# Feed-forward: down product one slot later, residual added right behind the second gate-and-up product

### What is the reference?

```python
def fp4_quant_dequant(x):                      # blocks of 16 along the last dim
    xb = x.reshape(shape[:-1] + (shape[-1] // 16, 16))
    scale = jnp.maximum(jnp.max(jnp.abs(xb), axis=-1, keepdims=True) / 6.0, 1e-12)
    xn = xb / scale
    idx = jnp.searchsorted(_MID, jnp.abs(xn))
    q = _GRID[idx] * jnp.sign(xn) * scale
    return q.reshape(shape)

def fp4_linear(x, w):
    return jnp.einsum('bsk,nk->bsn', fp4_quant_dequant(x), fp4_quant_dequant(w))

def _L0_ffn_ref(x, w_gate, w_up, w_down):      # H, I = 256, 704
    gate = fp4_linear(x, w_gate)
    y = fp4_linear(x, w_up)
    h = jax.nn.silu(gate) * y
    return fp4_linear(h, w_down)

x = x + _L0_attn_a_ref(_layernorm(x), ...)
x = x + _L0_ffn_ref(_layernorm(x), w_gate, w_up, w_down)
x = x + _L0_attn_b_ref(_layernorm(x), ...)
x = x + _L0_ffn_ref(_layernorm(x), w_gate, w_up, w_down)
```

### What was edited?

The down product moves from slot t + 3 to slot t + 4 of its tile and stands between the two gate-and-up products; the transposes of h stay in slot t + 3, behind the second of them. ScalarE copies the transposed h behind the second silu (in odd slots behind the magnitudes of z too). VectorE adds the residual right behind the slot's second product of gate and up: in even slots that is ahead of the rounding of h, in odd slots ahead of the block maxima of h. Stores and loads of the residual follow by a slot. No operation is added or removed.

```diff
--- before.py
+++ after.py
@@ -1040,12 +1040,12 @@
 
         def run(eng, slot):
 
-            for t in range(4):
+            for t in range(6):
                 slot(t, t % 2, t // 2)
-            with eng.Fori(2, pairs - 3) as i:
+            with eng.Fori(3, pairs - 3) as i:
                 for c in range(2):
                     slot(2 * i + c, c, i)
-            for t in range(2 * (pairs - 3), NTOK + 3):
+            for t in range(2 * (pairs - 3), NTOK + 4):
                 slot(t, t % 2, t // 2)
 
         def tile_in(t):
@@ -1077,12 +1077,12 @@
                 load_pair(i + 1)
 
             def slot(t, c, i):
-                if tile_in(t - 3):
-                    sp.wait_ge(added, t - 2)
+                if tile_in(t - 4):
+                    sp.wait_ge(added, t - 3)
                     sp.sem_inc(dma_gate, 1)
-                    sp.dma_start(dst_tile[t - 3, :, :], x_out[:, 1 - c, :]).then_inc(stored[1 - c], 16)
-                    if tile_in(t - 1):
-                        sp.dma_start(x_res[:, 1 - c, :], src_tile[t - 1, :, :]).then_inc(res_loaded[1 - c], 16)
+                    sp.dma_start(dst_tile[t - 4, :, :], x_out[:, c, :]).then_inc(stored[c], 16)
+                    if tile_in(t - 2):
+                        sp.dma_start(x_res[:, c, :], src_tile[t - 2, :, :]).then_inc(res_loaded[c], 16)
                 if c == 1 and pair_in(i + 3):
                     sp.wait_ge(z_done, i + 3)
                     sp.sem_inc(dma_gate, 1)
@@ -1238,10 +1238,10 @@
                         h_add(i - 1)
                     if tile_in(t):
                         h_product(t, c, i, 1)
+                    if tile_in(t - 4):
+                        add_down(t - 4, c, i - 2)
                     if pair_in(i - 1):
                         h_round(i - 1)
-                    if tile_in(t - 3):
-                        add_down(t - 3, 1, i - 2)
                     if pair_in(i + 2):
                         z_norm_stats(i + 2)
                 else:
@@ -1251,9 +1251,10 @@
                         z_divide(i + 2)
                     if tile_in(t):
                         h_product(t, c, i, 1)
+                    if tile_in(t - 4):
+                        add_down(t - 4, c, i - 2)
+                    if tile_in(t):
                         h_magnitude(i)
-                    if tile_in(t - 3):
-                        add_down(t - 3, 0, i - 1)
 
             run(dve, slot)
 
@@ -1305,12 +1306,12 @@
                     h_abs(i - 1)
                 if c == 1 and pair_in(i + 2):
                     z_apply(i + 2)
-                if tile_in(t - 3):
-                    h_copy(t - 3)
                 if tile_in(t):
                     silu(t, 1)
                 if c == 1 and pair_in(i + 2):
                     z_abs(i + 2)
+                if tile_in(t - 3):
+                    h_copy(t - 3)
                 if pair_in(i + 1):
                     z_copy(i + 1, c)
 
@@ -1362,12 +1363,12 @@
             def slot(t, c, i):
                 if tile_in(t):
                     gate_up(t, c, 0)
-                if tile_in(t - 3):
-                    turn_h(t - 3, 1 - c)
+                if tile_in(t - 4):
+                    down(t - 4)
                 if tile_in(t):
                     gate_up(t, c, 1)
                 if tile_in(t - 3):
-                    down(t - 3)
+                    turn_h(t - 3, 1 - c)
                 if pair_in(i + 1):
                     turn_z(i + 1, c)
```

### What did one profiled run look like?

How to read it: one execution, slowest core, us unless ns; L and a number is a source line. 1 busy time by engine, 2 the same in 40 slices (tenths; PEclk the granted TensorE clock), 3 DMA queues, 4 the chain that set the end, 5 groups by cost and what they waited for, 6 DMA issues and landing times. The chain is left out here.

```text
span 4062.6 us, 97872 instructions
## 1 busy us (share of the span) xinstructions
PE 3628.4 (89%) x29218; PEld 2386.0 (59%) x29218; DVE 3235.7 (80%) x9034; ACT 2181.8 (54%) x4615; POOL 919.5 (23%) x955
## 2 busy tenths in 40 slices
PE   4888888888988799999599999999999998899998
PEld 2455555555555566666366666666666666566666
DVE  7788888888887687876488878888888887777786
ACT  3566665665665333333376666666666665333333
POOL 3333333333331112221111111111111110121211
PEclk8999999999999899999799999999999999899999
DMA  4445344435333111111533333333223331111111
GB/s 95 83 93 101 74 90 100 81 77 109 80 75 66 37 44 41 44 41 39 145 70 69 71 67 71 59 59 64 59 59 71 70 63 36 32 46 42 43 44 36
DMA packets 268227, 268.89 MB, mean 66 GB/s; under 512 B 23760, under 2 KB 257104, under 8 KB 267856
## 3 DMA queue, kind: packets, MB, share of 16 engines
q1 hardware_dynamic: 257616, 247.62, 28.3%
q10 hardware_dynamic: 10240, 16.79, 1.7%
HBM read 163.65 MB, written 83.89 MB: 61 GB/s over the span
## 5 line engine op out<-in xcount | busy, mean ns | idle before, releaser
L597 DVE CUSTOM_DVE_ANT_0 b_biased<-b_s_ps,b_table 128x512 f32<-128x512 f32 x1024 | 692.4, 684 | 193.9 <-PE b_s_ps L851 179.7
L745 ACT ACTIVATE b_probs<-b_t_ps 128x512 f32<-128x512 f32 x1024 | 610.3, 596 | 428.0 <-PE b_t_ps L861 428.0
L861 PE MATMUL b_t_ps<-b_flip,b_shifted 128*128 128x128 f32 x4096 | 635.7, 279 | 0.7 <-DVE b_shifted L608 0.4
L861 PEld LDWEIGHTS b_t_ps<-b_flip,b_shifted 128*128 128x128 f32 x4096 | 528.6, 144 | 119.1 <-DVE b_shifted L608 18.6
L745 ACT ACTIVATE a_probs<-a_t_ps 128x128 f32<-128x128 f32 (+3 forms) x1024 | 441.4, 436 | 259.0 <-PE a_t_ps L861 238.8
L597 DVE CUSTOM_DVE_ANT_0 a_biased<-a_s_ps,a_table 128x128 f32<-128x128 f32 (+3 forms) x1024 | 487.3, 485 | 101.5 <-PE a_s_ps L851 45.2
L861 PE MATMUL a_t_ps<-ident,a_shifted 128*128 128x128 f32 x2560 | 471.0, 283 | 99.2 <-DVE a_shifted L608 93.1
L851 PE MATMUL b_s_ps<-b_k_stack,b_q_stack 96*128 96x512 bf16 x1024 | 406.0, 397 | 75.8 <-issue 50.6
L1355 PE MATMUL f_down<-wd_t,f_h_t 128*128 128x256 f32 x1536 | 368.9, 390 | 88.6 <-ACT f_h_t L1292 88.6
L608 DVE TENSOR_SCALAR b_shifted<-b_biased,b_top 128x512 f32<-128x512 f32 x768 | 433.3, 564 | 0.0
L861 PEld LDWEIGHTS a_t_ps<-ident,a_shifted 128*128 128x128 f32 x2560 | 297.3, 142 | 220.4 <-DVE a_shifted L608 119.7
(11 more groups left out here) (162 smaller groups left out, 5627.8 us busy)
## 6 DMA issues: line engine op xcount, KB each, us to landing
qk_parts<-a_parts SPq DMA_DIRECT2D x64, 384.0 KB, 2.6
a_q_stack<-qk_parts SPq DMA_DIRECT2D x192, 128.0 KB, 4.3
a_k_stack<-qk_parts SPq DMA_DIRECT2D x192, 128.0 KB, 4.3
qk_parts<-b_parts SPq DMA_DIRECT2D x64, 384.0 KB, 2.5
b_q_stack<-qk_parts SPq DMA_DIRECT2D x192, 128.0 KB, 4.1
b_k_stack<-qk_parts SPq DMA_DIRECT2D x192, 128.0 KB, 4.6
a_swapped<-a_plain ACTq DMA_DIRECT2D x128, 128.0 KB, 2.3
a_x_in<-in_x SPq DMA_DIRECT2D x16, 512.0 KB, 4.7
```

The costliest lines, as they stand in the source:

```text
L597: dve.tensor_tensor_reduce(out=biased[:, n % RING, 0:keys], in0=s_ps[n % RING][:, 0:keys], in1=table[:, 0 if rotary else head, first:first ...
L745: act.activation(probs[:, u % 2, m % G, 0:keys // P, :], t_ps[m % 2][:, 0:keys].rearrange("p (k q) -> p k q", q=P), ACT.Exp, scale=-1.0 if ...
L861: ins = pe.transpose(t_ps[m % 2][:, k * P:(k + 1) * P], shifted[:, m % RING, k * P:(k + 1) * P], (ident if rotary else flip)[:, :])
```

### How fast was the old version?

| | |
|---|---|
| median of 3 runs | 4082.59 us (4075.32 to 4083.95) |
| profiled execution: its own time, its span | 4064.41 us, 4062.6 us |
| granted TensorE clock, mean | 0.964 |
| TensorE matmul busy | 3628.4 us, 89% |
| VectorE busy | 3235.7 us, 80% |
| ScalarE busy | 2181.8 us, 54% |
| GpSimd busy | 919.5 us, 23% |
| down product (L1355), 1536 matmuls | 368.9 us busy, 88.6 us idle before them, released by the copy of h_t (L1292) |
| scaling h back on GpSimd (L1119), 128 operations | 174.9 us busy |
| first and last down product | 1366.6 and 4058.8 us |

### What happened to the run time?

Change in run time: +1.2%.

The changed kernel took 4127.29 us (median of 4 runs, 4117.77 to 4143.52) beside 4078.95 us of the kernel before (4 runs): a ratio of 1.0123, 95% interval 1.0085 to 1.0161. That is slower by 48 us.

What follows compares the result with a forecast made beforehand. The prediction took the feed-forward loop through VectorE, GpSimd and ScalarE to pace each pair. Growth of 0.33 to 0.38 us a pair added 20 to 24 us, tail chain unchanged, giving 4104 us, range 4088 to 4118 us.

Steps and rivals of the forecast that it cites:

- The direction: Whole kernel: slower, with a chance of 0.80 for slower by over 0.2%.
- VectorE, GpSimd and ScalarE close the loop of a pair: Feed-forward: VectorE rounds h, GpSimd scales and shifts, ScalarE applies the shift, VectorE takes z's maxima; about 18.2 us a pair.
- TensorE's wait for the copy of h_t: Feed-forward: the change takes this 1.33 us a pair off TensorE or moves it, without setting the pace.
- the even slot's addition costs 0.33 us a pair: Feed-forward, VectorE: standing ahead of the rounding of h, it delays GpSimd by 0.33 us.
- the odd slot's at most 0.05: Feed-forward, VectorE: this addition stays inside the loop; its new neighbours add at most 0.05 us.
- VectorE's wait for z: Feed-forward: VectorE waits 3.06 us a pair for z from ScalarE, and the change doesn't touch it.
- 31 to 32 pairs a stage make 20 to 24 us over 2 stages: Both feed-forward stages: a loop longer by 0.33 to 0.38 us a pair adds 20 to 24 us.
- 82 us come back if TensorE paces the pair: Feed-forward rival: 1.33 us saved over 62 pairs, about 4000 us; chance of faster by over 0.2% 0.09.

Runs made afterwards that it cites:

- second comparison: The changed kernel once more, unaltered, against the kernel before on one chip: 4108.4 us beside 4070.45 us, ratio 1.0099 (1.0082 to 1.0116).

### Why was the prediction wrong?

The forecast was 4104 us with a range of 4088 to 4118, slower by 22 us; the time was 4127 us, slower by 48 us, and 38 us in a second comparison. The direction was right. The size was not: about half of the loss was missing from it.

The outcome has two causes of about the same size:

- VectorE now adds the residual in front of the rounding of h in even slots, and that lengthens each pair of tiles in the feed-forward stages from 18.24 to 18.62 us. It makes 20.6 to 22.3 us in both stages together.
- The change unrolls two more slots of the feed-forward loop, which moves the programs of attention b, an unedited stage, by 31 instructions on VectorE and 153 on TensorE. Its loop then stands still once a turn with nothing to wait for, and takes longer. Attention b took 1526.9 and 1539.5 us in the changed kernel's two traces, beside 1510.4 and 1513.7 us: 13 to 29 us. The forecast had nothing for this.

Together the stages give 20.6 + 16.5 = 37.1 us in the second pair of traces, where the medians of the whole differ by 38.0 us, and 22.3 + 25.8 = 48.1 us in the first, where they differ by 48.3. That it agrees so closely is partly luck: the sums set single executions beside medians, and they leave out attention a, which took 11.3 us less in the one pair and 30.9 us more in the other.

Point by point:

- That VectorE, GpSimd and ScalarE close the loop of a pair, and not TensorE: right. TensorE's wait for the copy of h_t didn't go but grew from 1.3 to 1.7 us a pair. With the even slot's addition alone put back behind the rounding, the pair fell from 18.62 to 18.30 us, TensorE's and ScalarE's orders staying changed.
- That the even slot's addition costs 0.33 us a pair and the odd slot's at most 0.05: right in mechanism and nearly in size, 0.32 and 0.06 us.
- That VectorE's wait for z isn't touched: wrong, without harm. It grew from 3.06 to 3.85 us, since the addition had stood inside it.
- That 31 to 32 pairs a stage make 20 to 24 us over 2 stages: right for the feed-forward stages, 20.6 and 22.3 us in the two pairs of traces. The pairs at full pace were fewer, about 28 a stage, and the ends of the stages changed by a few us of their own.
- That 82 us come back if TensorE paces the pair: didn't happen.
- The step that failed is the sum. It had terms for the feed-forward stages only and so put the attention stages at no change, without a reason given, since no line of theirs is in the diff. The loop that starts at pair 3 instead of 2 had no cost in it. With that unrolling alone, all orders as before, the kernel took 4091.17 beside 4070.45 us, 20.7 us more, and attention b 1529.0 us.

That it is the place of the programs, and not the unrolled work, is shown from both sides. With 31, 153, 18, 9 and 8 instructions that only count up a semaphore put in front of attention b on VectorE, TensorE, ScalarE, GpSimd and SyncE of the kernel before, and nothing else changed, attention b went to 1538.2 us. With 225, 238 and 103 of them in the changed kernel on VectorE, ScalarE and TensorE, which with the unrolled ones make 256 each, it came back to 1511.3 us. Both kernels stand idle for the fill ahead of attention b, about as long, so that pause isn't the cause. The Trainium skill ("Runtime: NRT & Kernel Launch", section "Instruction fetch mechanics") gives 256 instructions as the 16 KiB block in which an engine loads its program; the profile's instruction queue moved packets of 16 KB (2.88 MB in 176), and a shift by 256 left no trace in the stage's time. That the waits are loads of instructions rests on this and on the packets that moved during one such wait; no row names the engine that a packet was for, and no other shift by whole packets was tried.

Of the engines, TensorE's place is the one that is shown to cost. VectorE's program moved alone stalls 13 times, 20.0 us in all, and costs nothing (attention b 1514.0 us; the whole 4071.48 beside 4072.98 us). TensorE's moved alone costs 12.6 to 15.9 us in its trace, and about 22 us by the medians less the fill. All five moved cost 24.5 to 27.8 us in their trace, but about 23 us by the medians less the fill. So that the other engines' places add to TensorE's isn't shown: most of the 12 us between those two traces are turns of the loop at a granted clock of 0.95 (7 of 12 against 3 of 12), and two traces of the changed kernel itself lie 12.6 us apart in this stage.

What stays open: how the stalls and the granted clock hang together. In the traces in which attention b is quick, nearly all turns of its loop take about 92.2 us at a granted clock of 0.96; in the slow ones they take about 92.5 us at 0.98 or about 95 us at 0.95. Open is also where in TensorE's loop the place does its harm. Its wait for issue at b_o_ps sums to 8.5 us with TensorE's program alone moved, and the one at b_s_ps, which before has too, grew from 50.6 to 54.5 us; together that is 12.4 us, near the 12.6 us and more that attention b lost. And attention a took 1351.9 us in the first trace of the changed kernel, and 1321.0 to 1336.4 us in the nine others of all kernels, the changed kernel's second trace among them (1325.1 us). In that long one the granted clock was 0.94 over the first 1350 us, beside 0.96 in before. It lies ahead of all that the change moves, so I don't charge it to the change; why that execution was slower wasn't tried.

### What carries over to other kernels?

Cost an edit of order by which wait the moved piece falls out of: an addition of 0.33 us that was free inside VectorE's wait for z cost 0.32 us a pair once it stood ahead of the work that another engine waits for. And where a kernel has long loops, count every unrolled copy as a change to all stages behind it: look in their waits for rows "issue" that come once a turn and weren't there before (a kernel can have some from the start), and before blaming or praising an edit by one or two per cent, time the kernel with the same unrolling and the old order.

### What did the runs show of the hardware?

- Where a loop's program lies decides how long its turns take: the same instructions took 92.2 us a turn in nearly all turns of four traces, and 91.6 to 95.7 us in six traces of kernels whose programs lay elsewhere. With VectorE's program moved on by 31 instructions and TensorE's by 153, a stall on VectorE was 1.9 to 3.0 us in the changed kernel; with VectorE's moved on by one more (32), it was 6.4 to 7.0 us, and the stage took no longer for it (1529.0 us).
- Stalls don't add up to time by their sum: 13 on VectorE with 20.0 us in all cost the stage nothing, and TensorE's, whose new row sums to 8.5 us, came with at least 12.6 us.
- The granted TensorE clock of an unedited loop went with its place too: 0.96 in 43 of 48 turns where it lay as before, but 0.95 in 31 and 0.98 in 34 of 72 turns where it had been moved, the turns at 0.95 some 2.5 us longer.
- Instructions that only count up a semaphore aren't nearly free: 153 of them on TensorE lengthened the stage by about 17 us, 0.11 us each on average; 225 on VectorE beside 238 on ScalarE lengthened it by 20 to 21 us, about 0.09 us each.
- An unchanged stage ahead of every edit (attention a) took 1321 to 1336 us in nine executions and 1352 us in one; single traces of two kernels differ by that much before the edit has had a say.
